# Four alignment products reordered and one expert's high passes placed ahead of the router's logits

**Profiler page.** The page is one execution under the profiler, slowest core; times in us unless marked ns, Lnnn a source line. Parts: engine busy times, 40 slices in busy tenths (PEclk is TensorE's granted clock), DMA queues, the critical chain, the costliest instruction groups (busy, mean ns, idle before and its releaser), DMA issues.

```text
span 102.6 us, 2186 instructions; the slowest of 8 cores (101.5 to 102.6 us)
## 1 busy us (share of the span) xinstructions
PE 81.1 (79%) x581; PEld 57.8 (56%) x581; DVE 88.4 (86%) x553; ACT 62.3 (61%) x122; POOL 43.2 (42%) x89
## 2 busy tenths in 40 slices
PE   3988880328999965399799597767999999999960
PEld 3976780308985645145449395456454656476840
DVE  5577793999999999999998988979689999998970
ACT  0926839699204395923999980015759999998000
POOL 7767939850000000882002579400405578648500
PEclk9999995555579997555799999999999999999999
DMA  2959541779000000000000000000000000000023
GB/s 36 280 144 297 144 71 23 87 111 335 32 0 3 0 0 3 3 6 0 0 0 3 0 10 5 2 0 0 0 6 0 0 0 3 0 0 0 6 101 104
DMA packets 9280, 4.66 MB, mean 45 GB/s; under 512 B 4154, under 2 KB 9220, under 8 KB 9268
## 3 DMA queue, kind: packets, MB, share of 16 engines
q1 hardware_dynamic: 7716, 3.53, 14.9%
q10 hardware_dynamic: 1392, 0.85, 3.0%
q0 software_dynamic: 160, 0.14, 0.8%
HBM read 3.70 MB, written 0.79 MB: 44 GB/s over the span
## 4 chain that ended last, share of the span: by engine, by line
PE 52%; DVE 14%; DMA 12%; ACT 10%; SPq 5%; issue 4%; DVEq 0%; ACTq 0%
PE bank L1030 12%; PE bank L1066 11%; DMA xt<-x 6%; DVE junk L1322 5%; PE bank L914 5%; DMA rw<-L_ffn_routing_W 4%; PE bank L897 4%; PE bank L928 4%; PE bank L869 4%; SPq L319 3%; PE bank L938 2%; ACT centred L596 2%; ACT spread L681 2%; DMA lane_rows<-dist 2%; ACT turned L572 2%
## 5 line engine op out<-in xcount | busy, mean ns | idle before, releaser
L1254 DVE TENSOR_TENSOR_SCAN arena<-arena,Dall 128x33 f32<-128x33 f32 x70 | 15.5, 221 | 1.6 <-DMA Dall<-lane_rows 1.6
L787 PE MATMUL bank<-ident,ones 128*128 128x128 f32 x66 | 11.6, 317 | 3.8 <-POOL ones L370 1.8
L914 PE MATMUL bank<-UF,gather 128*128 128x128 f16 x64 | 11.5, 250 | 3.5 <-DVE LF L1231 3.5
L1244 DVE TENSOR_TENSOR arena<-arena 128x32 f32<-128x32 f32 x70 | 13.5, 193 | 0.0
L1066 PE MATMUL bank<-w,Dall 128*128 128x256 f16 x108 | 13.1, 273 | 0.0
L1030 PE MATMUL bank<-xT,w 128*128 128x512 f16 x54 | 12.5, 380 | 0.3 <-ACT xT L548 0.3
L787 PEld LDWEIGHTS bank<-ident,ones 128*128 128x128 f32 x66 | 9.8, 220 | 5.1 <-issue 2.1
L1066 PEld LDWEIGHTS bank<-w,Dall 128*128 128x128 f16 x108 | 10.0, 98 | 3.0 <-issue 1.0
L914 PE MATMUL bank<-LF,gather 128*128 128x128 f16 x64 | 11.6, 252 | 0.0
L914 PEld LDWEIGHTS bank<-UF,gather 128*128 128x128 f16 x64 | 7.5, 118 | 7.0 <-DVE UF L1226 5.3
L1257 DVE STREAM_SHUFFLE arena<-arena 128x1 f32<-128x1 f32 x68 | 10.3, 151 | 0.0
(11 more groups left out here) (277 smaller groups left out, 207.4 us busy)
## 6 DMA issues: line engine op xcount, KB each, us to landing
w1f<-L_ffn_rW SPq DMA_DIRECT2D x2, 512.0 KB, 7.2
w2f<-L_ffn_rW SPq DMA_DIRECT2D x1, 1024.0 KB, 6.3
xt<-x SPq DMA_DIRECT2D x4, 128.0 KB, 4.3
ct<-ctx ACTq DMA_DIRECT2D x4, 128.0 KB, 4.6
out<-xt SPq DMA_DIRECT2D x2, 128.0 KB, 2.5
out<-xt ACTq DMA_DIRECT2D x2, 128.0 KB, 2.5
lane_rows<-dist SPq DMA_DIRECT2D x3, 64.0 KB, 1.8
w1f<-L_ffn_sW SPq DMA_DIRECT2D x1, 128.0 KB, 5.6
```

What stands on the lines that cost most here:

```text
L787: nc.tensor.matmul(o, ones[:, :], ident[:, :], start=True, stop=True)
L914: nc.tensor.matmul(pFlags[:, :, W * q:W * q + W], gather[:, kind, q, lanes_of], flags[:, rows, :], start=(n == 2 and kind == 0), stop=(n = ...
L1244: nc.vector.tensor_tensor(M[:, t, 1:W + 1], R[:, t, 1:W + 1], R[:, t, 0:W], ALU.min).then_inc(mrow, 1)
L1254: nc.vector.tensor_tensor_scan(R[:, t + 1, :], M[:, t, :], Dall[:, t, :], BIG, ALU.min, ALU.add).then_inc(costs, 1)
```

**Timings so far.**

| what | value |
|---|---|
| median of 3 runs | 104.11 us (103.89 to 104.2) |
| the profiled execution, its own time | 104.47 us |
| its span on the slowest core (core 2) | 102.6 us |
| spans of all cores | 101.5 to 102.6 us |
| busy: TensorE / VectorE / ScalarE / GpSimd | 79% / 86% / 61% / 42% of the span |
| chain that ended last | TensorE 52%, VectorE 14%, DMA 12%, ScalarE 10% |
| first mask product to the span's end | 69.4 to 102.6 us |

**Reference program.**

```python
# x, ctx: (32, 128, 256); E = 8 experts, top K = 2, plus one shared expert; h = 128
x = x + tanh(g_xattn) * align(ctx, layernorm(x))      # DTW path per batch; row j of the result is the
                                                      # sum of the ctx rows i that the path pairs with j
X = layernorm(x)
shared     = silu(X @ sW1 + sb1) @ sW2 + sb2
logits     = X @ routing_W.T + expert_bias
activation = sqrt(softplus(logits)); top_vals, top_idx = top_k(activation, 2)
routed     = sum_e combine[:, e] * (silu(X @ rW1[e] + rb1[e]) @ rW2[e] + rb2[e])
out = x + tanh(g_ffn) * (shared + routed)
```

**Change tried.** The products of masks 1 and 2 into `pE` are issued later: the order was T0 A0 T1 A1 T2 A2 T3 A3 (T = into the turned tokens, four matmuls; A = into the aligned ones, two) and becomes T0 A0 T1 T2 A1 T3 A2 A3. The four high passes of the third hidden layer, which stood behind the logits and the spread of the normalisers, stand in front of the logits.

```diff
-            for k in range(B):
-
+            def align_turned(k):
                 pe.wait_ge(mask_r, k + 1)
                 for i in range(KT):
                     for part in range(2):
...
                     if k == B - 1:
                         mm.then_inc(turn_ps, 1)
+
+            def align(k):
                 nc.tensor.matmul(pE[k], mask[:, k, :], cts[:, 0, k, :], start=False, stop=False, skip_group_check=True)
                 nc.tensor.matmul(pE[k], mask[:, k, :], cts[:, 1, k, :], start=False, stop=True,
                                  skip_group_check=True).then_inc(al, 1)
+
+            align_turned(0)
+            align(0)
+            align_turned(1)
+            align_turned(2)
+            align(1)
+            align_turned(3)
+            align(2)
+            align(3)
...
             hidden(0, range(4))
             hidden(1, range(4))
+            hidden(2, range(4))
             logits()
             spread_normalisers()
             hidden(0, range(4, 6))
             hidden(1, range(4, 6))
-            hidden(2)
+            hidden(2, range(4, 6))
             hidden(3)
             hidden(4)
             hidden(HOLD)
```

**Forecast.** The prediction took the chain through logits, gates and GpSimd's first low halves to set the second layer's start, about 0.5 us later. Keeping 0.4 of that, 104.11 + 0.4 = 104.5 us, range 104.0 to 104.85.

**Outcome.** Change in run time: +0.47%.

| | kernel before | with the change |
|---|---|---|
| median | 103.99 us (5 runs, 103.89 to 104.2) | 104.50 us (5 runs, 103.94 to 104.69) |
| ratio to the kernel before | 1 | 1.0047, 95% interval 1.0025 to 1.0070 |
| the profiled execution, slowest core's span | 102.6 us | 102.9 us (core 1) |

The kernel became 0.5 us slower, 0.3 to 0.7 us by the interval. A single core's span is a coarse measure of this: its first mask product starts anywhere from 68.3 to 69.7 us in the two profiled executions, since all that lies ahead of it (loads, cost recursion) varies by core. By that count the eight cores of each of these two kernels agree within 0.02 us.

The account below looks back on a forecast made before the run.

Parts of the forecast that it names:

- the chain through the logits, not TensorE's own work, starts the second layer: First second-layer product: logits, gates and GpSimd's first low halves set its start, so it comes about 0.5 us later.
- TensorE had idled 0.30 us ahead of that product: Before the first second-layer weights load at 80.85: TensorE idle 0.30 us, GpSimd's first low halves ending at 80.78.
- forecast 0.34: TensorE ahead of the first second-layer product: gains 0.34 us and only waits longer there.
- the turned tokens are ready 0.22 us sooner: Mask products: one pair less ahead of the last turned product, so ScalarE's copies and first hidden layer start 0.22 us sooner.
- the low parts slip by 0.3 us and still come ahead of the logits' new start: VectorE's statistics slip an estimated 0.3 us; low parts ready near 73.9 instead of 73.62, before logits at 74.3.
- the logits start 0.5 us later: Logits start: 73.77 - 0.22 - 0.12 + 0.87 = 74.3 instead of 73.77; VectorE's gate chain slips by the same 0.5 us.
- The four passes cost 0.86 us: Hidden passes ahead of the logits: eight took 1.96 us, and four more were to cost about 0.87 us.
- the 0.12 us of TensorE's wait: TensorE's wait for the low parts, 73.65 to 73.77, which the moved passes were to fill first.
- 0.1 us of the slip is made up later: From second layer to output: TensorE works almost without a gap, little made up; 0.4 of the 0.5 us kept.
- The allowance of 0.4 us: Whole kernel: the part of the 0.5 us slip kept to the end, added to 104.11 us.
- the 104.11 us that it started from: Time of the kernel before, as the prediction took it; the 0.4 us slip was added to it.

**Why the prediction was right, and where its terms were off.**

**The main cause.** The kernel with the change takes 104.50 us against 103.99 (ratio 1.0047, 1.0025 to 1.0070) because the router's logits start 0.36 us later, counted from the first mask product, and everything to the output depends on them: GpSimd's square root, its first low halves and the first second-layer product, and beside them the gates on VectorE, GpSimd's second low halves and the second group of second-layer products. Both groups of products start 0.36 us later. The last VectorE instruction comes 0.36 us later too, on every core. With the four passes moved and the mask products left alone it came 0.58 us later (ratio 1.0051, 1.0028 to 1.0073); with the mask products reordered and no pass moved, 0.11 us (1.0004, 0.9986 to 1.0023); with both and only two of the four passes moved, the same 0.11 us; with four passes more ahead of the logits, another 0.87 us. About 0.15 us of the measured 0.51 have no row of their own and lie inside the interval.

**That the chain through the logits, not TensorE's own work, starts the second layer: right for the kernel with the change, a tie in the kernel before.** Three hidden passes repeated ahead of the second layer, 0.65 us of TensorE work, left the last instruction of the kernel with the change where it was. In the kernel before, the same 0.65 us moved the first second-layer matmul from 11.46 to 12.10 us, counted from the first mask product, and the end by 0.48 us.

**That TensorE had idled 0.30 us ahead of that product: wrong.** That number is the idle time of the weight loads, and a load that nothing holds runs ahead of its matmul (by 0.21 us with the repeated passes, 11.89 and 12.10). The matmuls had no gap: in the kernel before the first second-layer matmul started at 80.88 us of its core while the row of the hidden passes ran until 81.04, and with the repeated passes it came 0.64 of 0.65 us later, so TensorE had about 0.01 us in hand. The 0.17 us that did not reach the end (0.65 - 0.48) were in hand one group later, where the second layer waits for GpSimd's second low halves. The conclusion held by the change itself: it gave TensorE 0.50 us (its hidden passes end at 11.12 instead of 11.62, forecast 0.34) and made the gate chain 0.36 us later, so that this chain alone set the start.

**That the turned tokens are ready 0.22 us sooner: right.** The first hidden pass moved from 2.27 to 2.05 us.

**That the low parts slip by 0.3 us and still come ahead of the logits' new start: mis-sized, and harmless.** They slipped by 0.11 us (4.20 to 4.31): the four statistics took 1.73 us with their waits instead of 1.62. With the passes in front this is hidden; with the mask products reordered alone it is the whole effect, since TensorE then waits 0.45 us for the low parts and the 0.22 us gained are lost in it.

**That the logits start 0.5 us later: the mis-sized term, 0.36 measured.** The four passes cost 0.86 us (2.82 against 1.96), as forecast. The sum took off the 0.22 us of the earlier start and the 0.12 us of TensorE's wait. It missed that the 0.12 us, counted from the end of the passes' row, were not all of TensorE's wait. Before, the logits started 0.12 us after the end of the passes' row; now they start 0.16 us ahead of its end (74.03 against 74.19), as matmuls that follow each other do. That is 0.28 us off, not 0.12: 0.86 - 0.22 - 0.28 = 0.36. The starts alone give the same, without the ends of matmul rows, which the profile models: from the first pass to the logits it took 2.66 us with twelve passes ahead and 3.53 with sixteen, so eight would take 1.79, and in the kernel before they took 2.08, 0.29 of it wait. In the Trainium skill, the page "TensorE: Matmul & The Clock Gate", section "Single matmul latency", puts the constant part of one matmul at the higher of the two clocks (the granted clock of this stretch is 1.00) at 166 ns, and "Step-by-step: what each phase is for" says that a stream hides it, the drain of one matmul lying under the fill of the next. The trace agrees: the logits start 0.16 us ahead of the modelled end of the passes.

**That 0.1 us of the slip is made up later: wrong.** Nothing is: 0.36 us at the logits are 0.36 us at the end. The allowance of 0.4 us landed near the mark by luck: a slip taken 0.17 us too large was cut by 0.1 us that nothing in the trace supported. The forecast of 104.5 us so owes part of its fit to two errors against each other; 0.36 us on the 104.11 us that it started from would have given 104.47, and on the 103.99 us of the comparison 104.35.

**What to carry to other kernels.**

Filler ahead of an instruction on the critical chain is free only as far as its end stays ahead of the slowest input of that instruction: here two passes of 0.22 us fitted, the next two cost 0.25 us, and four more their whole 0.87 us. Test a wait's slack by putting known work into it, and read where the work shows and where it is won back: the idle time shown for a weight load was 0.30 us, its matmul had 0.01 us in hand, and the end of the kernel 0.17. A step gained upstream (turned tokens 0.22 us earlier) pays only if the consumer's other input (the low parts, behind the statistics) does not slip at the same time.

**What was not expected of the hardware.**

One small VectorE subtraction takes 1.03 us where its neighbours of the same size take 0.19. Timeline of the kernel with the change, core 1:

```profile
79.84 0.19 DVE L1441 TENSOR_TENSOR oh<-eq,sorted_key 128x32 f32<-128x32 f32 x1
79.85 1.19 POOL L424 TENSOR_TENSOR Dall<-turned,Dall 128x512 f16<-128x512 f32 x1
80.06 1.03 DVE L1443 TENSOR_TENSOR oh<-oh 128x32 f32<-128x32 f32 x1
```

It starts while GpSimd makes the first low halves and ends at 81.09, just behind them (81.04); it took 1.03 us also in the kernel before and in the one with extra passes there, each time beside that same GpSimd instruction. In the Trainium skill, the page "SBUF — State Buffer", section "SBUF: two separate sides", says that a VectorE operation with two SBUF inputs and a GpSimd operation that reads SBUF take one port pair in turns, for a whole instruction. The trace agrees: the subtraction's longer time is about the rest of GpSimd's instruction (0.98 us). No run moved one of the two away from the other, so this stays a reading of the trace. The subtraction stands in the chain of the gates, for which GpSimd's second low halves wait; what the kernel would gain without the overlap was not measured.
